# Order of TensorE's and VectorE's work in the late expert tiles of a graph attention and expert kernel

### What does this kernel compute?

```python
logits = x @ gate_w + gate_b
top_probs, top_idx = top_k(softmax(logits), 2)        # two experts a row, their weights normalised
dispatch = sum(one_hot(top_idx) * top_probs / sum(top_probs))
hidden = silu(x @ w1[e]) * (x @ w2[e])                # for each expert e; x is normed here
out = x + sum_e(dispatch[:, e] * (hidden @ w3[e]))
```

### What does the change do?

In the late tiles TensorE's turn i now goes: rows of tile i + 1 transposed, hidden tile i - 2 transposed, then the long products of tile i in turn with the two triples of short products of tile i - 3. Before, it was hidden transposes, six short products, three long products, and the rows' transposes of the next tile. VectorE copies the rows of tile i + 1 between the gate product of tile i - 1 and the low half of tile i - 2; before, it copied the rows of tile i ahead of both. VectorE's first late tile is unrolled, and its loop leaves more turns behind it.

```diff
--- before.py
+++ after.py
@@ -807,6 +807,49 @@
                         last = nc.tensor.matmul(y_bank[b4], hh, wl, start=False, stop=(k == 1))
                     last.then_inc(y_ps, 1)
 
+            def expert_late(i, k8, out_of, in_of):
+
+                if before(i + 1, SLOTS):
+                    pe.wait_ge(xt_done, i + 1)
+                    transpose_rows(i + 1, (k8 + 1) % 8)
+                if before(i, SLOTS + 2):
+                    b4, b2 = (k8 - 2) % 4, k8 % 2
+                    pe.wait_ge(hid_done, i - 1)
+                    for k in range(2):
+                        last = nc.tensor.transpose(bank[2 + b2][:, k * P:(k + 1) * P], hid_sb[:, b4, k * P:(k + 1) * P], id32[:, :])
+                    last.then_inc(ht_ps, 1)
+
+                def first_layer(n, x, w):
+
+                    if before(i, SLOTS):
+                        b4, b2 = k8 % 4, k8 % 2
+                        if n == 0:
+                            pe.wait_ge(xt_done, i + 1)
+                        done = nc.tensor.matmul(bank[b2][:, :], xt_sb[:, b4, x * P:(x + 1) * P], w[:, bass.ds(in_of, 1), :],
+                                                start=(n == 0), stop=(n == 2))
+                        if n == 2:
+                            done.then_inc(h_ps, 1)
+
+                def second_layer(k):
+
+                    b4 = (k8 - 3) % 4
+                    if k == 0:
+                        pe.wait_ge(ht_lo_done, i - 2)
+                    hh, hl = ht_hi[:, b4, k * P:(k + 1) * P], ht_lo[:, b4, k * P:(k + 1) * P]
+                    wh = w3_hi[:, bass.ds(out_of, 1), k * D:(k + 1) * D]
+                    wl = w3_lo[:, bass.ds(out_of, 1), k * D:(k + 1) * D]
+                    nc.tensor.matmul(y_bank[b4], hh, wh, start=(k == 0), stop=False)
+                    nc.tensor.matmul(y_bank[b4], hl, wh, start=False, stop=False)
+                    done = nc.tensor.matmul(y_bank[b4], hh, wl, start=False, stop=(k == 1))
+                    if k == 1:
+                        done.then_inc(y_ps, 1)
+
+                first_layer(0, 0, w12_hi)
+                second_layer(0)
+                first_layer(1, 1, w12_hi)
+                second_layer(1)
+                first_layer(2, 0, w12_lo)
+
             expert_of = dict(enumerate(early))
 
             def load_expert(t):
@@ -833,8 +876,7 @@
             pe.wait_ge(sched_done, 2)
             load_expert(EARLY)
             for i in range(EARLY, SLOTS + 3):
-                expert_out(i, i % 8, expert_of[i - 3])
-                expert_in(i + 1, (i + 1) % 8, expert_of.get(i))
+                expert_late(i, i % 8, expert_of[i - 3], expert_of.get(i))
                 if i + 1 < SLOTS:
                     load_expert(i + 1)
 
@@ -1353,19 +1395,22 @@
                     dve.wait_ge(xt_ps, i + 1)
                     nc.vector.tensor_copy(xt_sb[:, k8 % 4, :], xt_bank[k8 % 4].bitcast(F16)).then_inc(xt_done, 1)
 
-            def gate_and_split(i, k8):
+            def gate_and_split(i, k8, between=lambda: None):
                 if at_least(i, 1) and before(i, SLOTS + 1):
                     b4 = (k8 - 1) % 4
                     dve.wait_ge(act_done, i)
                     nc.vector.tensor_tensor(hid_sb[:, b4, :], act_sb[:, b4, :], bank[b4 % 2][:, H:2 * H], ALU.mult).then_inc(hid_done, 1)
+                between()
                 if at_least(i, 2):
                     b4 = (k8 - 2) % 4
                     dve.wait_ge(ht_hi_done, i - 1)
                     nc.vector.tensor_tensor(ht_lo[:, b4, :], bank[2 + b4 % 2][:, 0:H], ht_hi[:, b4, :], ALU.subtract).then_inc(ht_lo_done, 1)
 
             def expert(i, k8):
-                copy_rows(i, k8)
-                gate_and_split(i, k8)
+
+                if isinstance(i, int) and i == EARLY:
+                    copy_rows(i, k8)
+                gate_and_split(i, k8, lambda: copy_rows(i + 1, (k8 + 1) % 8))
 
             def last_mix():
 
@@ -1425,7 +1470,7 @@
                     find_rows()
                 if i == 15:
                     copy_slots(2, EARLY)
-            spread(dve, expert, SLOTS + 2, 8, EARLY, 2, done=EARLY)
+            spread(dve, expert, SLOTS + 2, 8, EARLY + 1, 4, done=EARLY)
 
 
             for n, i in enumerate(reversed(range(5))):
```

### Where does the old version spend its time?

The page is one execution under the profiler, slowest core; times in us unless marked ns, Lnnn a source line. Parts: engine busy times, 40 slices in busy tenths (PEclk is TensorE's granted clock), DMA queues, the critical chain, the costliest instruction groups (busy, mean ns, idle before and its releaser), DMA issues.

```text
span 444.4 us, 13873 instructions
## 1 busy us (share of the span) xinstructions
PE 394.3 (89%) x4218; PEld 330.4 (74%) x4218; DVE 371.9 (84%) x1063; ACT 321.3 (72%) x809; POOL 272.1 (61%) x375
## 2 busy tenths in 40 slices
PE   0887799999999999999999999999599889999910
PEld 0555699999999999999999999999365656666600
DVE  4989997999999999999999998979878557777716
ACT  1676767787877777778878787777478868888810
POOL 4544834466758585758576675867266776666630
PEclk9999999999999999999999999999989999999965
DMA  8600479757675766676766768020324544333149
GB/s 228 246 0 2 130 244 328 259 192 221 196 253 177 259 191 213 192 218 215 244 212 229 230 196 265 23 79 25 76 78 132 127 113 107 80 84 90 33 131 332
DMA packets 47752, 73.87 MB, mean 166 GB/s; under 512 B 5690, under 2 KB 29887, under 8 KB 47716
## 3 DMA queue, kind: packets, MB, share of 16 engines
q1 hardware_dynamic: 40884, 58.22, 43.4%
q0 software_dynamic: 5568, 13.24, 8.3%
q10 hardware_dynamic: 1264, 1.97, 1.2%
HBM read 60.29 MB, written 10.69 MB: 160 GB/s over the span
## 4 chain that ended last, share of the span: by engine, by line
PE 65%; DVE 13%; issue 8%; SPq 4%; DMA 3%; POOL 3%; ACT 2%; POOLq 0%; ACTq 0%; DVEq 0%
PE o_ps L685 16%; PE o_ps L686 8%; PE bank L657 8%; PE bank L652 8%; PE bank L653 8%; PE bank L654 8%; POOL expert_rows L578 3%; PE bank L781 2%; DVE ss L1036 2%; SPq L340 1%; PE bank L794 1%; PE bank L783 1%; PE bank L782 1%; DVE p_lo L1070 1%; DMA x_sb<-in_x_dram 1%
## 5 line engine op out<-in xcount | busy, mean ns | idle before, releaser
L685 PE MATMUL o_ps<-f_aug,p_hi 128*128 128x257 f16 x676 | 130.9, 273 | 2.0 <-DVE p_lo L1070 2.0
L902 ACT ACTIVATE p_hi<-bank 128x512 f16<-128x512 f32 x169 | 101.0, 598 | 41.4 <-PE bank L657 40.2
L1070 DVE TENSOR_TENSOR p_lo<-bank,p_hi 128x512 f16<-128x512 f32 x169 | 115.3, 683 | 12.9 <-ACT bank L905 11.0
L686 PE MATMUL o_ps<-f_aug,p_lo 128*128 128x129 f16 x676 | 121.8, 219 | 0.0
L905 ACT ACTIVATE bank<-bank 128x512 f32<-128x512 f32 x169 | 100.8, 596 | 0.0
L652 PE MATMUL bank<-qk_hi 128*128 (+1 forms) x338 | 92.0, 272 | 2.7 <-DVE mask L1063 2.7
L657 PE MATMUL bank<-id,mask 128*128 128x128 f16 x676 | 93.0, 219 | 0.0
L654 PE MATMUL bank<-qk_hi,qk_lo 128*128 (+1 forms) x338 | 92.1, 273 | 0.0
L653 PE MATMUL bank<-qk_lo,qk_hi 128*128 (+1 forms) x338 | 92.1, 272 | 0.0
L1063 DVE TENSOR_SCALAR mask<-adj_sb 128x512 f16<-128x512 int32 x169 | 87.8, 524 | 3.3 <-DMA adj_sb<-in_adj_dram 3.3
L578 POOL DMA_INDIRECT expert_rows<-adj_sb,y_idx x67 | 65.6, 979 | 25.8 <-issue 22.8
(11 more groups left out here) (179 smaller groups left out, 824.9 us busy)
## 6 DMA issues: line engine op xcount, KB each, us to landing
adj_sb<-in_adj_dram SPq DMA_DIRECT2D x24, 768.0 KB, 5.0
adj_sb<-in_adj_dram SPq DMA_DIRECT2D x12, 1024.0 KB, 5.0
adj_sb<-in_adj_dram SPq DMA_DIRECT2D x12, 767.0 KB, 5.9
w_raw<-in_L_ffn_w_dram POOLq DMA_DIRECT2D x12, 512.0 KB, 5.2
adj_sb<-routed_rows SPq DMA_DIRECT2D x67, 65.0 KB
rows<-f_half SPq DMA_DIRECT2D x24, 128.0 KB, 4.4
out_dram<-x_sb SPq DMA_DIRECT2D x5, 320.0 KB, 4.2
qk_hi<-expert_rows SPq DMA_DIRECT2D x4, 320.0 KB, 7.0
```

The costliest lines, as they stand in the source:

```text
L685: nc.tensor.matmul(o_ps[:, a, 0:LO + D], p_hi[:, b, at], f[:, 0:LO + D], start=first, stop=False)
L686: last = nc.tensor.matmul(o_ps[:, a, 0:D + 1], p_lo[:, b, at], f[:, 0:D + 1], start=False, stop=final)
L902: nc.scalar.activation(p_hi[:, b, :], bank[b][:, :], ACT.Exp).then_inc(p_hi_done, 1)
L1070: nc.vector.tensor_tensor(p_lo[:, b, :], bank[b][:, :], p_hi[:, b, :], ALU.subtract).then_inc(p_lo_done, 1)
```

### What were the times without the change?

| what | value |
|---|---|
| time, median of 3 runs (lowest to highest) | 446.17 us (444.89 to 447.34) |
| the profiled execution: time, span | 446.4 us, 444.4 us |
| mean granted TensorE clock | 0.974 of full speed |
| busy share of the span: PE, VectorE (DVE), ScalarE (ACT), GpSimd (POOL) | 89%, 84%, 72%, 61% |
| period of a late tile (two starts of L781 in a row: 391.05, 392.45) | 1.40 us |
| idle before L1354 in the stretch from 372 to 412 us, released by L726 | 9.9 us in 29 waits |
| idle before L978 in the same stretch, released by L783 | 5.3 us in 28 waits |
| last start of L781 (tile 66) | 420.5 us |
| last start of the scatter L578 | 425.72 us |

### What was expected?

The prediction took late tiles to be bound by a two-tile loop through two in-order queues, 2.94 to 3.05 us, or 1.47 to 1.53 a tile instead of 1.40. Forty tiles add 2.8 to 4.8 us: 449.5 us, range 445.2 to 452.3.

### Faster or slower?

Change in run time: +0.46%.

The changed kernel took 447.41 us (median of 15 runs, 446.64 to 450.5) against 445.92 us for the kernel before (15 runs, 444.45 to 448.13): a ratio of 1.0046 with a 95% interval of 1.0026 to 1.0065. It is slower by about 2.0 us by this ratio, by 1.5 us between the two medians.

What follows compares the result with a forecast made beforehand.

Steps and rivals of the forecast that it cites:

- The old bound: Late tiles, old kernel: a TensorE-VectorE loop, not products alone, leaves a 0.07 us hole per 1.40 us tile; TensorE alone about 1.33.
- The new loop's terms: Late tiles: steps from row transposes through ScalarE's scaling, Silu, gate product and row copy back to TensorE, 2.94 to 3.05 us.
- Copy to TensorE is 0.44: Late tiles, last step of the two-tile loop: from VectorE's row copy to TensorE's work takes 0.44 us.
- The sum: Forty late tiles, each 0.07 to 0.12 us longer, add 2.8 to 4.8 us, less what the first and last few escape.
- Nothing behind them changes: After the late tiles: the work that follows them was claimed to stay the same, adding no time.
- less what the first and last few escape: First and last few late tiles: they escape the added 0.07 to 0.12 us, lowering the 2.8 to 4.8 us total.
- The long products between the short ones: TensorE, late tiles: interleaving them saves next to nothing, as short products already run back to back.
- The strongest way to the other side: Late tiles: Silu starts once its input is there, waits overlap more, 40 tiles give back 2.8 us: 443.4 us.

### Why the prediction held, and where it was off

The prediction was 449.5 us, slower by 3.3, and the kernel became slower: 447.41 us against 445.92, by 1.5 us between the medians and by about 2.0 by the ratio of 1.0046. The direction, the range and the mechanism were right. The size was not: the change is within 0.5%, to which the prediction gave a chance of 0.22, and not over it, to which it gave 0.66. **The main cause is a loop over two tiles through ScalarE's in-order queue.** With the three long products of the first layers put between the six short ones of the second, the last short product starts 1.06 us after the row transposes that begin a turn of TensorE, where it was 0.62; ScalarE must do the scaling that reads it before the next Silu; the gate product waits for Silu; the row copy now stands behind the gate product; and TensorE's turn after next begins with a wait for that copy. One round took 2.85 us, and the late tiles went from 1.400 to 1.442 us each. Three cuts, one at a time, show it: with both triples of short products after the first long product a tile took 1.362 us, with the scaling moved behind the next Silu 1.353, with the copy put ahead of the gate product 1.363. With every late scaling done twice, 0.27 us more in the queue, a round took 3.10 us, a tile 1.554 and the kernel 451.51 us.

Point by point:

- The old bound. The prediction said that a loop of row transposes, copy and first long product left a hole of 0.07 us in each tile, and that TensorE alone would need about 1.33. The changed kernel's shortest turns take 1.31 to 1.32, so the hole was there and the change did remove it. It was given back to the new loop, with 0.04 more.
- The new loop's terms. Predicted and measured: to the last short product 1.06 and 1.06; to the scaling 0.26 and 0.26; to the gate copy 0.34 and 0.34; to Silu 0.08 to 0.19 and 0.10; to the gate product 0.42 and 0.41; to the copy 0.34 and 0.34. **The mis-sized term is the last, "Copy to TensorE is 0.44": it measured 0.34.** The 0.44 was the distance from the copy to a long product in the kernel before, 0.14 from the copy's end to that product's weight load; the row transposes now start 0.06 after the copy's end. With 0.34 the predicted round is 2.84 to 2.95 and its lower end is right. The trace before shows where the difference lies: there the wait for the copy stands on an address instruction of 46 ns in TensorE's queue, ahead of the long product, which starts 0.04 after the copy's end, and the weight load follows 0.05 after it, in all 29 turns from 372 to 412 us. On the transposes the wait stands on the weight load itself.
- The sum. "Forty tiles at 0.07 to 0.12 more give 2.8 to 4.8 us": it was 0.042 by the mean of 36 periods, and 1.50 us over 39, about half of the lower end.
- "Nothing behind them changes", "less what the first and last few escape". This was not right in its parts. The hand-over from the early tiles to the late ones, of which tile 27 is the first, costs 1.03 us: the second layer's last product comes 0.44 later in its turn, and it also waits while tile 27's rows are copied, with 0.67 from that tile's row transposes to the next ones. The last three tiles give the 0.44 back; and the last scatter starts 1.65 instead of 1.30 us after the last scaling. GpSimd's scatters, 1.28 us apart at the closest, do not keep up with the final scalings, which start 1.03, 1.40 and 0.97 apart. Together they are 0.94 us, read from one pair of traces and not tested alone (the hand-over's part, 6.72 us instead of 5.69, came again as 6.72 to 6.75 in three of the four kernels tried on top of the change). That the time came out as near to the forecast as it did is partly luck: the tiles cost less than the prediction said, and the hand-over and the end, which it took to cost nothing or less, made up for a part of it.
- The long products between the short ones save nothing by themselves: right. Short ones start 0.05 to 0.06 us apart in both orders.
- The strongest way to the other side, that the hole simply goes and 443.4 us remain, came about only where the loop was cut, and there not in full: 444.6 to 445.1 us, with ratios of 0.9969 to 0.9993 to the kernel before, the last of them (0.9971 to 1.0016) not to be told from 1.

The step of 0.27 us that the second scaling added, where every scaling was done twice, is less than the 0.36 us that the row gives for it. The Trainium skill ("ScalarE: Activation LUTs", section "What ACT_TABLE_LOAD costs") states that activations back to back overlap by about 93 ns; the trace agrees, with 0.27 between starts against 0.37 of duration.

### What carries over to other kernels?

When work is reordered on one engine, follow each result into the next engine's queue and ask what stands behind it there: an operation that waits for a late input holds back all that follows it in that queue, even where the engine has idle time to spare. Add up every closed round, through all engines and over as many tiles as it spans, and divide by the tiles; the period is the largest such quotient, here 2.85 / 2 against TensorE's own 1.32. Move the late consumer behind the urgent work, or make its input earlier: here that took 0.09 and 0.08 us off a tile. And price the first and the last turns by themselves: here they cost 0.94 us, and a new order that gains 0.04 us on each of 40 tiles hardly pays for them.

### What did the runs show of the hardware that was not expected?

- From the end of the row copy to the weight load that waited for it passed 0.06 us at the row transposes, where the wait stands on the load itself, and 0.14 at the long product of the kernel before, where it stands on an address instruction of 46 ns ahead of the load.
- TensorE's read of one expert number from a table takes 0.30 us in its queue (median; 0.44 at most), and 41 of the 45 turns over 1.335 us in the three kernels without the loop began 0.16 to 0.17 us after the end of such a read.
- GpSimd's indirect scatter of 128 rows takes 0.98 us in the timeline and in none of the six traces starts less than 1.28 us after the one before. If that is a floor for a tile, which was not tested, it lies only 0.04 us under TensorE's 1.32.
